# Two layers of attention and feed-forward: the distance term of the first attention in two 64-row halves of the array, 8 steps by 4 taps

**Trace summary.** One profiled execution on the slowest core, in us unless ns is written; L12 is line 12 of the kernel. 1 busy time (PEld: TensorE's weight loads), 2 busy tenths in 40 slices (PEclk: granted clock), 3 DMA queues, 4 the chain that ended last, 5 costly groups with the idle time before them and its releaser, 6 DMA issues.

```text
span 435.7 us, 9658 instructions; the slowest of 8 cores (432.4 to 435.7 us)
## 1 busy us (share of the span) xinstructions
PE 326.5 (75%) x3890; PEld 251.8 (58%) x3890; DVE 277.5 (64%) x747; ACT 183.8 (42%) x445; POOL 48.6 (11%) x54
## 2 busy tenths in 40 slices
PE   0739778392899999898772889998685548886875
PEld 0527667371688887675661555565574435554654
DVE  4593455269566556657442899999356628997435
ACT  1422221031445454445211477777563205775560
POOL 4360000019130030000010000000000100000000
PEclk9985996687799999999797899999999586998998
DMA  8600027560040400000202000000000285000000
GB/s 192 218 1 2 0 73 180 128 131 0 2 99 2 98 3 2 2 2 2 64 13 53 21 2 2 4 2 2 2 2 1 72 146 72 2 2 2 2 1 26
DMA packets 19147, 17.66 MB, mean 41 GB/s; under 512 B 1184, under 2 KB 18080, under 8 KB 18464
## 3 DMA queue, kind: packets, MB, share of 16 engines
q1 hardware_dynamic: 19104, 17.05, 16.6%
HBM read 12.59 MB, written 4.46 MB: 39 GB/s over the span
## 4 chain that ended last, share of the span: by engine, by line
PE 48%; DVE 24%; ACT 10%; issue 8%; DMA 7%; POOL 1%; SPq 1%; POOLq 0%; DVEq 0%; ACTq 0%
PE SB L840 8%; PE MB L937 6%; PE SB L872 6%; DVE MX L1233 5%; DVE DG L1245 4%; PE SB L811 3%; PE SB L823 3%; DVE NM L1241 3%; PE TB L740 3%; ACT PT L1083 3%; DVE xn L1289 3%; DMA QH<-q_scratch 2%; ACT sq L1144 2%; DMA QO<-slots_q 2%; ACT DG L1065 2%
## 5 line engine op out<-in xcount | busy, mean ns | idle before, releaser
L1233 DVE TENSOR_REDUCE MX<-SB 128x128 bf16<-128x512 f32 (+3 forms) x122 | 107.9, 896 | 16.6 <-PE SB L811 8.1
L1083 ACT ACTIVATE PT<-SB 128x512 f32<-128x512 f32 x156 | 85.0, 595 | 59.2 <-PE SB L872 59.2
L1065 ACT ACTIVATE DG<-negident_b,NM 128x128 bf16<-128x128 bf16 x97 | 37.4, 401 | 73.1 <-DVE NM L1241 72.1
L872 PE MATMUL SB<-DG,ones_b 128*128 128x512 bf16 x156 | 47.9, 386 | 20.3 <-DVE DG L1245 10.5
L1241 DVE TENSOR_REDUCE NM<-TB 128x2 f32<-128x256 bf16 (+2 forms) x83 | 38.8, 468 | 30.9 <-PE TB L852 30.6
L811 PE MATMUL SB<-QO,KO 128*128 128x128 bf16 x368 | 35.6, 232 | 19.4 <-DMA KO<-slots_k 7.9
L840 PE MATMUL SB<-QH,W 128*128 128x128 f32 x320 | 49.3, 292 | 0.0
L723 POOL TENSOR_TENSOR rs<-var,minus_half 128x2 f32<-128x2 f32 x16 | 11.1, 691 | 288.8 <-DVE nhvar L1271 288.8
L811 PEld LDWEIGHTS SB<-QO,KO 128*128 128x128 bf16 x368 | 24.1, 104 | 32.1 <-issue 18.9
L740 PE MATMUL TB<-ident_b 128*128 128x128 bf16 x550 | 38.4, 234 | 4.8 <-POOL rs L723 4.8
L840 PEld LDWEIGHTS SB<-QH,W 128*128 128x128 f32 x320 | 41.9, 197 | 0.0
(11 more groups left out here) (216 smaller groups left out, 428.4 us busy)
## 6 DMA issues: line engine op xcount, KB each, us to landing
QH<-q_scratch SPq DMA_DIRECT2D x4, 1024.0 KB, 9.1
W<-packed_dram SPq DMA_DIRECT2D x1, 1874.0 KB, 15.3
PT<-packed_dram SPq DMA_DIRECT2D x1, 968.5 KB, 8.3
W<-packed_dram SPq DMA_DIRECT2D x1, 932.0 KB, 10.5
slots_k<-K SPq DMA_DIRECT2D x4, 192.0 KB, 4.9
slots_q<-Q SPq DMA_DIRECT2D x4, 192.0 KB, 3.4
KP<-slots_k SPq DMA_DIRECT2D x4, 192.0 KB
QP<-slots_q SPq DMA_DIRECT2D x4, 192.0 KB
```

The source lines that it names most:

```text
L872: pe.matmul(SB[:, r, BANK * half:BANK * half + BANK], ones_b[:, :], row.broadcast_to([P, BANK // n, n]), start=False, stop=True, skip_grou ...
L1065: ins = act.activation(DG[:, r, i, :], negident_b[:, :], ACT.Copy, scale=NM[:, r, i:i + 1])
L1083: act.activation(probs(a, 2 * it + hg)[:, t, h0:h0 + nh, i0:i0 + ni], slots(a, r)[:, t, :, :], ACT.Exp, scale=8.0 ** -0.5).then_inc(draine ...
L1233: ins = dve.tensor_reduce(dst, src, AX.X, ALU.max)
```

**Timings so far.**

- time, 3 runs: 437.98 us median (437.81 to 453.11)
- profiled execution, slowest core: span 435.7 us
- spans of the 8 cores: 432.4 to 435.7 us
- granted TensorE clock, mean of the cores: 0.901 to 0.917
- PE busy: 326.5 us (75%), 3890 matmul records
- PEld busy: 251.8 us (58%), 3890
- DVE busy: 277.5 us (64%), 747
- ACT busy: 183.8 us (42%), 445
- chain that ended last: PE 48%; DVE 24%; ACT 10%; issue 8%; DMA 7%
- first attention's distance matmuls (L840): 85.1 to 202.4 us of the span

**Reference program.**

```python
def _L0_attn_b_ref(x, Wq, bq, Wk, bk, Wv, bv, Wo, bo, rel_table):      # b=8 (one per core), n=512, h=16, d=8, MAX_LEN=128
    ...
    scores_content = jnp.einsum('bhid,bhjd->bhij', Q, K)
    rel_pos = jnp.clip(pos[:, None] - pos[None, :] + MAX_LEN - 1, 0, 2 * MAX_LEN - 2)
    rel_emb = rel_table[rel_pos]
    scores_pos = jnp.einsum('bhid,ijd->bhij', Q, rel_emb)
    scores = (scores_content + scores_pos) / np.sqrt(d).astype(np.float32)
    attn = jax.nn.softmax(scores, axis=-1)
    out = jnp.einsum('bhij,bhjd->bhid', attn, V)
    ...
    return jnp.einsum('bne,fe->bnf', out, Wo) + bo
```

**Modification.** The array is used as two halves of 64 rows, each with 8 steps of the table's 8 features, so each key tile takes 4 taps of 64 columns instead of 2 of 128. Key tiles are dealt to the two banks of a unit by parity (0 and 2, 1 and 3), the even ones on rows 0 to 63 and the odd ones on rows 64 to 127. All distance matmuls of a unit come at its end, and they alternate between the halves.

```diff
-TAPS = 2
-STEPS = 16
+TAPS = 4
+STEPS = 8
 IB = STEPS * TAPS
...
+        def bank_of(a, s):
+
+            return s % 2 if a == POS else s // (BANK // (shape(a)[0] * shape(a)[1]))
+
+        def place_of(a, s):
+
+            return 2 * (s % 2) + s // 2 if a == POS else s
...
                 sp.dma_start(QH[:, it % 2, :, :].rearrange("p h i -> p (h i)"),
-                             q_scratch[it].rearrange("d h i -> d (h i)").unsqueeze(0).broadcast_to([STEPS, 8, H * P])
+                             q_scratch[it].rearrange("d h i -> d (h i)").unsqueeze(0).broadcast_to([P // 8, 8, H * P])
...
+            def by_distance(r, it, hg, q, b, s, c):
+
+                rows = slice(ROWS * b, ROWS * b + ROWS)
+                y = DELTAS[0] + TAPS - 1 - (P * it + IB * q - P * s) - c
+                four = slots(POS, r)[:, place_of(POS, s), :, :].rearrange("p (u g) i -> p u g i", u=2)
+                qh = QH[:, it % 2, :, :].rearrange("p (u g) i -> p u g i", u=2)
+                b0 = IB * q + c
+                return pe.matmul(four[:, :, :, c:IB:TAPS], w("relwin")[rows, y:y + P],
+                                 qh[rows, :, 4 * hg:4 * hg + 4, b0:b0 + IB - c:TAPS], start=False, stop=False,
+                                 skip_group_check=True)
...
-                per_bank = BANK // (nh * ni)
                 begun = False
                 for s, jt in keys(a, it).items():
-                    if s // per_bank != half:
+                    if bank_of(a, s) != half:
                         continue
...
-                    four = sc[:, s, :, :].rearrange("p (u g) i -> p u g i", u=2)
+                    four = sc[:, place_of(a, s), :, :].rearrange("p (u g) i -> p u g i", u=2)
...
-                for s, jt in keys(a, it).items() if a == POS else ():
-                    dl = P * it + IB * q - P * jt
-                    if s // per_bank != half or dl not in DELTAS:
-                        continue
-                    four = sc[:, s, :, :].rearrange("p (u g) i -> p u g i", u=2)
-                    qh = QH[:, it % 2, :, :].rearrange("p (u g) i -> p u g i", u=2)
-                    for c in range(TAPS):
-                        y = DELTAS[0] + TAPS - 1 - dl - c
-                        b0 = IB * q + c
-                        ins = pe.matmul(four[:, :, :, c:IB:TAPS], w("relwin")[:, y:y + P],
-                                        qh[:, :, 4 * hg:4 * hg + 4, b0:b0 + IB - c:TAPS], start=False, stop=False,
-                                        skip_group_check=True)
+                if a == POS and last:
+
+                    near = [[s for s, jt in keys(a, it).items() if bank_of(a, s) == b and P * it + IB * q - P * jt in DELTAS]
+                            for b in range(2)]
+                    for n in range(max(map(len, near))):
+                        for c in range(TAPS):
+                            for b in range(2):
+                                if n < len(near[b]):
+                                    ins = by_distance(r, it, hg, q, b, near[b][n], c)
...
+                    to = slice(half, NT, 2) if a == POS else t
                     act.wait_ge(scores_shifted, ev.c["shifted"] - len(halves) + 1 + n)
-                    act.activation(probs(a, 2 * it + hg)[:, t, h0:h0 + nh, i0:i0 + ni], slots(a, r)[:, t, :, :], ACT.Exp,
+                    act.activation(probs(a, 2 * it + hg)[:, to, h0:h0 + nh, i0:i0 + ni], slots(a, r)[:, t, :, :], ACT.Exp,
...
-    s["onehot"] = ((np.arange(IB)[None, :] // TAPS) % STEPS == r[:, None] // 8).astype(f)
+    s["onehot"] = ((np.arange(IB)[None, :] // TAPS) % STEPS == r[:, None] % ROWS // 8).astype(f)
...
-    s["relwin"] = np.concatenate([wide[:, (STEPS - 1 - a) * TAPS:(STEPS - 1 - a) * TAPS + RWC] for a in range(STEPS)], axis=0)
+    s["relwin"] = np.concatenate([wide[:, (STEPS - 1 - a) * TAPS:(STEPS - 1 - a) * TAPS + RWC] for _ in range(P // ROWS) for a in range(STEPS)], axis=0)
```

**Forecast.** TensorE was taken to set the pace in the first attention, with weight loads as the price. To 438 us it added 8 for 384 turns at 0.122 us and about 3 for lost overlap: 448.5 us, range 438 to 471.

**Effect.** The edit cost 8.2% of the run time.

The changed kernel takes 473.5 us (median of 4 runs, 471.97 to 478.18) against 437.89 us: 1.0816 times as long, with a 95% interval of 1.0782 to 1.0849. That is 35.6 us slower. In some executions the cores of one die show a lower clock and take longer; the ratios leave these out, the medians and ranges of time do not.

What follows compares the result with a forecast made beforehand.

Steps and rivals of the forecast that it cites:

- The weight load is the price of a record, whatever its columns and rows.: First attention's distance matmuls: a record costs about 0.11 us with fewer columns or half the rows; records double to 640.
- Loads and matmuls of the two halves run side by side.: Distance matmuls on the two row halves: a pair of records costs one, taken as likelier; 8 us more than before.
- The rival, that the loads of the halves queue: Distance records: 640 at 0.11 to 0.122 us, 71 to 78 us, kernel 466 to 473 us; less likely, no chance given.
- 384 turns: Distance records in the first attention, halves paired: 384 turns at 0.122 us, 47 us, 8 us more than before.
- 3 us for overlap lost in switching: Switching between full and half arrays loses some overlap: about 3 us, an estimate, a tenth of the gap between cases.
- The bank split and the later first-half distance term move work by under a microsecond a unit and take none away.: Order of distance matmuls in each attention unit: under a microsecond a unit moved, no work removed, no term added.
- All prices were taken at the full clock.: First attention's records: priced at 0.122 us from the chain of waits, or 0.11 between loads; no clock term.

**Why the prediction was wrong.**

The prediction said 448.5 us, with a range to 471, and the kernel took 473.5 us. The direction was right, the size was not.

The main cause of the outcome is the clock together with the number of records, 12 to 16 us and about 12 us of the 31.7 us that the stretch of the distance matmuls grew. The change doubles the records of the float32 matmuls (two records a matmul), half of the units have a tile whose records find no partner in the other row half, and with these matmuls TensorE stays at a granted clock of 0.5 for 35 us longer. With the order of the change kept but the full array and 128-column matmuls put back, the kernel took 445.0 us; the half arrays bring the other 30 us. In the stretch of the distance matmuls, 117.1 us long before and 148.8 us after, the 31.7 us come from three sources:

- The order, 5.9 us, shown by the run of the order alone on the full array (445.0 us, 1.0128 times the kernel before).
- The records at the full clock, about 12 us: 16 units of 2.01 us and 16 of 1.09 us are 49.6 us, against about 38 us in the run of the order alone (1.36 to 1.44 us and 0.90 to 0.99 us a unit).
- The clock, 12 to 16 us. The time at a granted clock of 0.5 rises from 14.1 us in the run of the order alone to 49.7 us. A unit of the changed kernel with two near key tiles takes 5.07 us at the half clock and 3.30 at the full clock, one with three takes 7.80 and 4.34 (medians over the eight cores), so each us at the half clock loses 0.35 to 0.44 us. The cores agree: their stretch grows by 0.44 us for each us at the half clock (144.4 us with 41.0, 156.5 with 68.8). This share is an estimate, 35.6 us times 0.35 to 0.44; no run had half arrays at the full clock throughout.

The time without any matmul shrank by 3 us from the order alone to the change. The sum is then 27 to 30 us, and 1 to 4 us stay open.

Point by point:

**The weight load is the price of a record, whatever its columns and rows.** Right at the full clock. With the 128-column matmuls of the kernel before cut in two on the full array, 64-column records came every 0.113 us and the kernel took 473.2 us. On 64 rows a tile without a partner had its loads 115 ns apart. At the half clock the same loads came 213 ns apart, on 64 rows as on 128. The Trainium skill (TensorE: Matmul & The Clock Gate, LDWEIGHTS) gives columns / 1.2 ns for a load, so 107 ns for 128 columns whatever the rows. By the distance from load to load the trace agrees at the full clock, with 110 to 115 ns, and differs at the half clock, with 213.

**Loads and matmuls of the two halves run side by side.** Right, and the prediction took it for the likelier case. Loads start 6 to 7 ns apart in pairs, the pairs about 112 ns. With the halves one after the other instead of in turn the kernel took 514.5 us. The rival, that the loads of the halves queue, forecast 466 to 473 us and nearly hit the time, but by luck: at the full clock 24 records took 2.01 us, not 24 times 0.11.

**384 turns (a pair of records, or one without a partner) at 0.122 us, 47 us, 8 us more than before, and 3 us for overlap lost in switching.** Near. The bursts sum to 49.6 us at the full clock, against 39.8 before (16 times 0.98 + 0.53 and 16 times 0.98), so 9.8 us more. That switching between full and half arrays took part of it is not shown.

**"The bank split and the later first-half distance term move work by under a microsecond a unit and take none away."** This step failed. It looked at the work and not at what the work covered. The distance matmuls of the first bank had hidden the row maxima ahead of the shift. Moved behind it, with the full array kept, they left TensorE idle ahead of many shifts (14 short waits for 9.1 us on core 5, where there had been 5 for 2.3): 7.4 us more without a matmul in the mean of the cores, 5.9 us more in the stretch, 1.3% of the kernel by itself.

**All prices were taken at the full clock.** This is the step that cost the most: the sum of turns had no term for the clock, which cost 12 to 16 us. It took 0.122 us a turn from a stretch with a granted clock of 1.00, although a burst of 16 half-array records takes 1.90 us at 0.50 and 1.09 at 1.00. Before the change the clock came back at 88 us on core 5, 4 us into the attention (and was lost again for 10 us from 102 us on); after it, only at 125 us. Idleness alone does not hold it down. In the run with each bank's distance matmuls back in their own half, matmuls filled 40.00 of 40 us at a granted clock of 0.50, and the kernel took 560.0 us. With as many distance matmuls of as many columns on all 128 rows, in the kernel before, a stretch filled as fully had 1.00 and the kernel took 473.2 us. A filler of 90 more matmuls ahead of the attention kept the clock up to the first unit, where it fell, and gained nothing (1.0786 times the kernel before, against 1.0816 without it).

The Trainium skill (TensorE: Matmul & The Clock Gate, Part 1) says the clock goes by how busy TensorE has been. Read as time with a matmul in flight, this case's traces differ from it, and they decide: 40.00 of 40 us busy, at 0.50. In the order of the change, distance matmuls of 128 rows by 128 columns left 14 us at the half clock; 128 rows by 64 columns (in a kernel that counts the distance term twice) left 45; two halves of 64 rows by 64 columns side by side left 50; and one such half at a time left 98. So fewer rows and fewer columns each went with more time at the half clock. It is not the whole account: with each bank's distance matmuls right behind its content matmuls, one half at a time left 182.5 us and 128 rows by 64 columns 29.2. What makes the chip hold the clock down stays open.

**What to carry to other kernels.**

Before cutting a matmul into row halves, count the weight loads: where float32 loads of 128 columns set the pace, halves side by side can give back what the doubled number of loads took (1.09 us for two tiles here, against 0.90 to 0.99 on the full array), and a tile without a partner pays in full. Give the granted clock of the stretch a term of its own in the sum. Matmuls on fewer rows and columns came with more time at the half clock here, and a profile that shows TensorE busy does not rule that out. When matmuls are moved behind a wait, price what they covered there, not what they cost.

**What the runs showed of the hardware.**

- With matmuls in flight for 40.00 of 40 us, TensorE ran at a granted clock of 0.50 in a stretch with the distance matmuls on 64 of the 128 rows (25 of the 40 us), and at 1.00 in one as full with them on all rows (26 of the 40 us).
- At the full clock, float32 weight loads of 128 columns into rows 0 to 63 and rows 64 to 127 start mostly 6 to 7 ns apart when they alternate, with one such pair every 110 to 112 ns; singly they come every 109 to 120 ns, and at the half clock about every 213 ns.
- A float32 record with 128 columns of weights costs 0.11 to 0.12 us with 64 or with 128 moving columns; one with 16 columns of weights and 128 moving columns costs 0.031 us.
- Eight cores with the same program spent 41 to 69 us of the same stretch at the half clock: the changed kernel's spans differ by 15.8 us between cores (460.2 to 476.0), where they differed by 3.3 us before.
